# The mask of adjacency slot 6, made by VectorE instead of GpSimd, in a fused GNN and mixture-of-experts kernel

## What was changed

The mask of slot 6 is a VectorE instruction like those of the other late slots. In `weights_pass` it stands between `square(c, 4)` and `add_agg`, in chunk 0 between `square(0, 4)` and `post0_b`. GpSimd's `mask` is gone, with its two semaphores; ScalarE waits for slot 6 on the common counter `s_mask`.

```diff
@@ gpsimd
-            less = h0[:, 0:GT // D, :].rearrange("p b d -> p (b d)")
-            def mask(c):
-                pool.wait_ge(s_in[BY_POOL], 16 * (c + (C + 1)))
-                nc.gpsimd.tensor_tensor(out=carrier[:, 0, :], in0=nothing[:, :], in1=nothing[:, :], op=ALU.add)
-                nc.gpsimd.tensor_scalar(less, ring[:, BY_POOL, :], 1.0, None, ALU.is_lt).then_inc(s_less, 1)
-                pool.wait_ge(s_less, c + 1)
-                nc.gpsimd.tensor_tensor(out=ring[:, BY_POOL, :], in0=ring[:, BY_POOL, :], in1=less,
-                                        op=ALU.mult).then_inc(s_pmask, 1)
-            mask(0)
-            with pool.Fori(1, C) as c:
-                mask(c)
-                scatter_rows(c - 1)
-            scatter_rows(C - 1)
+            with pool.Fori(0, C) as c:
+                scatter_rows(c)
@@ scalar, start(c, g)
-                if g == BY_POOL:
-                    act.wait_ge(s_pmask, c + 1)
-                else:
-                    act.wait_ge(s_mask, c * (LATE - 1) + (C * EARLY + g - EARLY + 1 - (g > BY_POOL)))
+                act.wait_ge(s_mask, c * LATE + (C * EARLY + g - EARLY + 1))
@@ vector, chunk 0
             square(0, 4)
+            late_mask(0, 6)
             post0_b(C - 1)
@@ vector, weights_pass(c)
                 square(c, 4)
+                late_mask(c, 6)
                 add_agg(c + (C - 1), c - 1)
                 square(c, 5)
```

More of the change, by code:

```diff
@@ L68, in gnn_ffn_gnn_moe_kernel @@
     LATE = G - EARLY
-    BY_POOL = 6
     SQUARES = 3
@@ L201, in gnn_ffn_gnn_moe_kernel @@
         s_mask = sem("s_mask")
-        s_less = sem("s_less")
-        s_pmask = sem("s_pmask")
         s_keep = sem("s_keep")
```

## The computation

```python
x = x + adj @ (layernorm(x) * w0)                       # first pass over adj
x = x + layernorm(x) @ ffn_w.T + ffn_b
msg = layernorm(x) @ W + B
weights = where(adj < 1, exp(-(1/adj - 1)**2 / 0.5), 0) # second pass over adj
x = x + weights @ msg
x = x + moe(layernorm(x))                               # 8 experts, top 2, hidden 512
```

## Where the time went without the edit

| | |
|---|---|
| time, median of 3 (lowest to highest) | 861.48 us (858.44 to 887.9) |
| profiled execution, its own time / span | 857.86 us / 855.7 us |
| PE / DVE / ACT / POOL busy | 79% / 63% / 59% / 31% of the span |
| second pass | from about 300 to 640 us |
| ScalarE waits for GpSimd's mask (L509 behind L402) | 59.0 us in 6 waits |
| TensorE waits for z before t2 (L918 behind L628) | 58.3 us in 6 waits |
| mask by VectorE, L643 | 56 times, 2337 ns on the mean |

### One profiled run, no edit

The page is one execution under the profiler, slowest core; times in us unless marked ns, Lnnn a source line. Parts: engine busy times, 40 slices in busy tenths (PEclk is TensorE's granted clock), DMA queues, the critical chain, the costliest instruction groups (busy, mean ns, idle before and its releaser), DMA issues.

```text
span 855.7 us, 9757 instructions
## 1 busy us (share of the span) xinstructions
PE 673.4 (79%) x2470; PEld 389.5 (46%) x2470; DVE 537.7 (63%) x1323; ACT 503.0 (59%) x413; POOL 268.6 (31%) x243
## 2 busy tenths in 40 slices
PE   1889999999999678996859595959593399999960
PEld 0334454454454333443324242424242299999950
DVE  5945548548547887787777869696936144444425
ACT  0578558668669559794959595959570033333320
POOL 1000000000000403165654647372812355555550
PEclk9999999999999988998979797979896599999995
DMA  8897796897886834555536363645200688877509
GB/s 278 338 355 286 304 347 256 349 342 290 348 342 254 352 129 160 188 211 191 178 122 240 110 249 119 214 154 199 71 7 24 200 261 243 239 230 225 178 22 288
DMA packets 58277, 190.33 MB, mean 222 GB/s; under 512 B 7545, under 2 KB 32900, under 8 KB 40848
## 3 DMA queue, kind: packets, MB, share of 16 engines
q1 hardware_dynamic: 51264, 179.89, 59.9%
q0 software_dynamic: 4544, 8.47, 2.8%
q10 hardware_dynamic: 2448, 1.74, 0.7%
HBM read 160.73 MB, written 30.24 MB: 223 GB/s over the span
## 4 chain that ended last, share of the span: by engine, by line
issue 38%; POOL 25%; PE 13%; DMA 7%; ACT 7%; DVE 4%; POOLq 2%; DVEq 2%; SPq 1%; ACTq 0%
POOL sorted_rows L415 9%; PE accB L912 6%; POOL picked L431 6%; PE accA L912 6%; POOL h L399 5%; POOL ring L402 4%; DMA ring<-in_adjT 3%; DMA early<-ring 2%; ACT ring L477 2%; ACT ring L478 2%; ACT ring L476 2%; DMA xs<-in_x 2%; DVEq L595 2%; SPq L354 1%; DVE ring L643 1%
## 5 line engine op out<-in xcount | busy, mean ns | idle before, releaser
L912 PE MATMUL accA<-ring,h 128*128 128x512 f32 x256 | 122.0, 624 | 31.4 <-DMA ring<-in_adjT 27.5
L643 DVE SCALAR_TENSOR_TENSOR ring<-ring 128x2048 f32<-128x2048 f32 x56 | 129.6, 2337 | 21.5 <-PE accA L912 19.2
L912 PE MATMUL accB<-ring,msg 128*128 128x512 f32 x256 | 120.2, 613 | 17.0 <-ACT ring L526 17.0
L912 PE MATMUL accB<-ring,h 128*128 128x512 f32 x256 | 113.5, 593 | 0.0
L509 ACT ACTIVATE ring<-ring 128x2048 f32<-128x2048 f32 x40 | 75.9, 1897 | 61.0 <-POOL ring L402 59.0
L912 PE MATMUL accA<-ring,msg 128*128 128x512 f32 x192 | 99.8, 675 | 4.0 <-DMA ring<-early 4.0
L398 POOL TENSOR_TENSOR carrier<-nothing 128x1 int32<-128x1 int32 x8 | 1.6, 200 | 321.1 <-DMA ring<-in_adjT 321.0
L415 POOL DMA_INDIRECT sorted_rows<-rows,posu x64 | 87.0, 1359 | 23.6 <-issue 23.6
L476 ACT ACTIVATE ring<-ring 128x2048 f32<-128x2048 f32 x24 | 45.9, 1911 | 82.0 <-DVE ring L643 82.0
L912 PEld LDWEIGHTS accA<-ring,h 128*128 128x128 f32 x256 | 49.3, 200 | 91.8 <-issue 78.0
L526 ACT ACTIVATE ring<-ring 128x2048 f32<-128x2048 f32 x40 | 76.2, 1905 | 21.1 <-DVE ring L724 20.0
(11 more groups left out here) (120 smaller groups left out, 945.5 us busy)
## 6 DMA issues: line engine op xcount, KB each, us to landing
ring<-in_adjT SPq DMA_DIRECT2D x104, 1024.0 KB, 5.2
kept<-in_experts SPq DMA_DIRECT2D x39, 514.0 KB, 3.4
early<-ring SPq DMA_DIRECT2D x16, 1024.0 KB, 4.8
ring<-early SPq DMA_DIRECT2D x16, 1024.0 KB, 5.5
kept<-sorted_rows SPq DMA_DIRECT2D x39, 130.0 KB, 3.3
ring<-picked SPq DMA_DIRECT2D x16, 256.0 KB, 5.2
kept<-in_b SPq DMA_DIRECT2D x39, 64.0 KB, 3.8
out<-xs SPq DMA_DIRECT2D x8, 256.0 KB, 4.4
```

Source lines behind the costliest of these rows:

```text
L643: nc.vector.scalar_tensor_tensor(out=ring[:, g, :], in0=ring[:, g, :], scalar=1.0, in1=ring[:, g, :], op0=ALU.is_lt, op1=ALU.mult).then_in ...
L912: last = nc.tensor.matmul(acc[half][:, :], feats[:, j, :], tiles[:, jj * T:(jj + 1) * T], start=(j % (NB // 2) == 0), stop=(j % (NB // 2) ...
```

## Measured

Change in run time: -6.2%.

The kernel after the change takes 806.18 us (median of 10 runs, lowest 801.23), the kernel before 864.52 us (median of 10, lowest 854.34). The ratio is 0.938, 95% interval 0.935 to 0.942: 6% faster.

What follows compares the result with a forecast made beforehand. The prediction took the second adjacency pass's loop through VectorE's stalled layer norm, z and TensorE's second transposes to set the period. 41.5 us (chunks 2 to 7), 7 and 2 made together 50, plus 2 for clock: 809 us, range 797 to 823.

Steps and rivals of the forecast that it cites:

- The steady chunks: Chunks 2 to 7, second adjacency pass: 9.2 us stall removed, 2.27 us mask added, net 6.9 us each, 41.5 us together.
- the stall and not ScalarE's wait sets the period: Second pass: VectorE's small operations, held during GpSimd's mask, delay z and all behind it; 9.2 us per chunk.
- The mask's price: Second pass, ahead of add_agg: one new VectorE mask on the path that sets the period, 2.27 us per chunk.
- The clock: TensorE before the second transposes: less idle time, so some following matmuls may run at the higher clock; 2 us, perhaps 10.
- Chunks 0 and 1: Start of the second pass: some 7 us back in chunk 0, 2 us in chunk 1 for its shorter overlap.
- The other side: VectorE's small operations stay long, held by something else; eight 2.27 us masks join its full queue; about 878 us; no separate chance.

## Looking back

### Why the prediction was right

The main cause: GpSimd's compare and multiply over 128 x 2048 elements, running beside VectorE's layer norm, held VectorE up by 9.2 us per chunk on the path that sets the period. With only those two operations put back, on data that nobody uses, the new kernel went from 806.18 to 877.15 us; with ScalarE's wait for them added as well it took 873.59 us, no more.

- **The steady chunks.** Predicted: 9.2 us of stall go, a mask of 2.27 us comes, net 6.9 us in each of chunks 2 to 7, 41.5 us. Measured: 43.5 us. In chunks 4 to 7 the step held: from the first transposes to the second (t1 to t2) each gained 7.0 us, 17.9 to 10.9. The layer norm in it, from the residual addition to the last normalisation, went from 15.2 us (470.12 to 485.29) to 5.9 us (447.50 to 453.44), so 9.2 us went, and the mask stands in front with 2.2 us. In chunks 2 and 3 the stretch gained only 3.5 and 6.1 us, so that the stall brought 37.7 us and not 41.5. The rest came between t2 and the next t1: some 3 us in chunk 2, where GpSimd's mask had ended 4.8 us after z and TensorE then waited for ScalarE's late slots (3.69 and 0.62 us, against 1.47 after), and 2.8 us by the clock. That the total is so near is in part luck.
- **That the stall and not ScalarE's wait sets the period.** The prediction named both and counted only the stall, on the ground that z leads to all that follows. The runs bear it out. With the stall put back and ScalarE not waiting for GpSimd, nothing of the gain was left (877.15 us). The trace before agrees: both end within 0.4 us (484.99 and 485.35), but ScalarE, once released, runs out of work twice, 0.60 us until TensorE has ended the group behind z and 1.51 us until the gate scores, so it was ahead. There is a limit that the prediction did not name: the wait is a second loop close behind. With a late release of slot 6 and no stall the kernel took 827 us (delay too short) and 851 us (delay 2.3 us too long); at the length of before its loop is estimated at 41.8 us, against 44.8 for the kernel before and 37.4 after. By this estimate a change that removed only the stall, and left ScalarE waiting for GpSimd, would have brought 3.0 of the 7.4 us per chunk. The sum came out because the change cuts both loops at once.
- **The mask's price.** Counted as 2.27 us per chunk. Beside the stall it cost less: with stall and wait restored and VectorE's mask kept, the kernel was 1.4% slower, 12 us or 1.5 us for each of eight masks. There z is done when GpSimd's multiply is, and what the trace shows of the mask is that one scatter ahead of that multiply takes 0.9 us longer. Against a kernel that is rid of the stall it costs 3.9 us: without any mask of slot 6 the kernel took 782.3 us.
- **The clock.** Predicted: 2 us, perhaps 10, from a shorter idle time of TensorE before t2. It measured 4.3 us, mostly not where it was expected. In chunks 2 to 7, where the idle time fell from 10.47 to 3.44 us in the steady state, the transposes and the group behind them gained 1.1 us in all: the transposes went from 1.11 to 0.66 us, but the group took 5.30 us, against 5.17 before. More came where little was expected, 3.0 us behind t2 of chunk 0 and 1.7 us behind that of chunk 1, less 1.5 us that another group in chunk 0 lost. With the mask left out, and 1.23 us of idle time, the group took 3.60 us at a granted clock of 1.00, against 0.70 in the kernel after. The Trainium skill, TensorE: Matmul & The Clock Gate, "What's actually happening", has the clock halved for an idle array until it is busy again; these rows agree with that.
- **Chunks 0 and 1.** Predicted 7 and 2 us; measured 5.0 and 2.1. The 7 us were the steady sum, but in chunk 0 TensorE had waited only 5.69 us for z; now it does not wait there, and no more could come back. The 2 us were to come from a shorter overlap of GpSimd's mask with the layer norm of chunk 1. That layer norm was never held, since the mask fell on a square (6.05 us instead of 2.28) ahead of it, and t1 to t2 took 9.51 us before and 9.42 after. What came, came between t2 of chunk 0 and t1 of chunk 1 (40.6 to 38.6 us), 1.5 us of it by the clock. The number of chunk 1 was luck.
- **What no term covers.** Of the 52.6 us between the two profiled spans, 2.6 fell in the first pass, where the programs are alike.
- **The other side** (small operations held by something else, 878 us) is refuted by the run with GpSimd's two operations put back: a VectorE operation of 0.16 us took 4.29 us as soon as they were there. Where GpSimd did only one-element work for as long, all 96 normalisations of z stayed between 336 and 348 ns.

The Trainium skill states the same mechanism in SBUF — State Buffer, "Who interferes with whom": VectorE and GpSimd share a pair of SBUF ports, held as a lock for a whole instruction, against VectorE operations with two SBUF inputs or in a two-port mode. The rows agree in what is held (the two-input Newton step and the `tensor_scalar` normalisation) and in that ScalarE's operations of 1.9 us do not stretch (40 of one line took 1.89 to 1.92 us in the run with the stall alone). They differ in length, by GpSimd spans that are themselves rough: a GpSimd compare of 5.38 us held VectorE for 4.29 us, and eight small VectorE operations, two-input ones among them, then ran before its span ended.

### What to carry to other kernels

An operation moved to a less busy engine can cost the busy one more than doing it itself: 2.2 us of VectorE work, given to GpSimd, cost VectorE 9.2 us of stall. Look for it in the trace as small instructions of one engine that are many times longer than their siblings, always beside streaming work of the other; busy shares hide it. Where a wait and a stall end together, look at which engine runs out of work next, and put each back alone, because removing one may leave the loss with the other: here all of it stayed with the stall. Count an addition ahead of TensorE not only by its own length but by the clock that the matmuls behind it lose. And check a sum chunk by chunk, since a total can be right by parts that are not.

### What the runs showed of the hardware

- GpSimd was held too. In the kernel with only the late release of slot 6 and the longer delay, its one-element memsets and drains, 0.21 us each, were preceded by 4.2 to 5.1 us of idle time in chunks 2 to 6, by 1.5 us in chunk 7 and by 0.1 us in chunk 1. In the long gaps VectorE finished a layer norm and made a square of 2.28 us; but eight scatters had also just been issued, and ahead of chunk 1 none. Whether VectorE's work or the drain behind the scatters held GpSimd was not tried; in chunk 1 the memsets went on beside such a square.
- An idle time of TensorE of 3.44 us cost as much of the next group (5.30 us) as one of 10.47 us (5.17 us); one of 1.23 us cost nothing (3.60 us). The length alone does not decide: behind an idle time of 2.79 us a group took 3.60 us in the kernel before (at 317.62) and 5.30 us in the kernel without the mask (at 308.36).
- One of the eight scatters took 1.90 us beside VectorE's 128x2048 mask and 0.96 us without it, so VectorE's streaming operation goes along with a longer GpSimd operation as well.
